# Small stages of a four-layer graph kernel written out, its sort done by compare steps, and identity rows written by POOL

## The edit

The hardware loops of `edge_out`, `graph_conv`, `quantile_out` and `gru` are written out in Python, so that PE reads the graphs in place; the staging copies go (only `quantile_out` keeps its sum on POOL). PE's order puts the next round's transposes ahead of this round's products. `edge_out` takes the last 64 hidden columns of two graphs in one transpose and one product. The sort becomes a network of maxima and minima over half of the pairs at a time. In `gru` the order of the engines is new, with a third buffer for `xT` and a second for `msgT`. POOL writes the identities of `neighbours` in four copies; in `edge_mlp` POOL's last subtraction is split into two.

```diff
# neighbours
-            sp.wait_ge(hot_in, 16 * 12)
-            for half in range(2):
-                rows = slice(A_ROW[half], A_ROW[half] + HALF)
-                sp.dma_start(moving[rows, half].rearrange("p c l b j -> p (c l b) j"),
-                             t.eyeb[rows, rows].unsqueeze(1).broadcast_to([HALF, HID, HALF])).then_inc(hot_in, 16)
             body(CH // 2 - 1)
...
+            gp.wait_ge(hot_in, 16 * 12)
+            for half in range(2):
+                rows = slice(A_ROW[half], A_ROW[half] + HALF)
+                for c in range(2):
+                    gp.tensor_copy(moving[rows, half, c].rearrange("p l b j -> p (l b) j"),
+                                   t.eyeb[rows, rows].unsqueeze(1).broadcast_to([HALF, HID // 2, HALF])).then_inc(set_gp, 1)
# edge_mlp
-                    link(gp.tensor_tensor(out=t.hm[:, flat(g), :].rearrange("p o h -> p (o h)"), in0=rv[:], in1=part[:], op=ALU.subtract))
+                    for hm, at in ((t.hm_wide, slice(0, P)), (t.hm_rest, slice(P, HID))):
+                        link(gp.tensor_tensor(out=hm[:, flat(g), :].rearrange("p o h -> p (o h)"), in0=rv[:, at], in1=part[:, at], op=ALU.subtract))
# edge_out
-                gp.tensor_tensor(out=stage[:, p], in0=t.hm[:, bass.ds(j * N, N)], in1=nil[:], op=ALU.add).then_inc(staged, 1)
...
+            def turn(j, p):
+                at_least(pe, copied, 2 * (j - 1))
+                for a in range(2):
+                    g = N * j + 2 * a
+                    for q in range(2):
+                        pe.transpose(hTp[:, p, 2 * q + a], t.hm_wide[:, g + q], t.eye[:])
+                    last = pe.transpose(hTp[:, p, 4 + a], t.hm_rest[:, g:g + 2].rearrange("p g h -> p (g h)"), t.eye[:])
                 last.then_inc(turned, 1)
+
+            def product(j, p):
                 pe.wait_ge(copied, 2 * (j + 1))
...
+                for a in range(2):
+                    at = 2 * C * a
+                    pe.matmul(y[:, p, at:at + 2 * C], hT[:, p, 2, a], w2two[:].rearrange("p q c -> p (q c)"),
+                              start=a == 0, stop=False, skip_group_check=True)
+                    for q in range(2):
+                        last = pe.matmul(y[:, p, at + C * q:at + C * q + C], hT[:, p, q, a], w2[:], start=False, stop=True,
+                                         skip_group_check=True)
                 last.then_inc(made, 1)
...
+            turn(0, 0)
+            for j in range(B // N):
+                if j + 1 < B // N:
+                    turn(j + 1, (j + 1) % 2)
+                product(j, j % 2)
# graph_conv
-                gp.tensor_tensor(out=hstage[:, p], in0=hn[:, bass.ds(j * N, N)], in1=nil[:, :, 0:C], op=ALU.add).then_inc(staged, 1)
-                at_least(gp, made_z, j - 1)
-                gp.tensor_tensor(out=astage[:, p], in0=t.adjT[:, bass.ds(j * N, N)], in1=nil[:], op=ALU.add).then_inc(staged, 1)
...
-                    last = pe.matmul(zp[:, p, g * C:(g + 1) * C], astage[:, p, g], yw[:, p, g], start=True, stop=True)
+                    last = pe.matmul(zp[:, p, g * C:(g + 1) * C], t.adjT[:, N * j + g], yw[:, p, g], start=True, stop=True)
# sort_columns (HALVES = 2, PART = 16 pairs)
+        MERGES = [(size, dist) for size in (2, 4, 8, 16, 32, 64, 128) for dist in (64, 32, 16, 8, 4, 2, 1) if dist < size]
...
-                    for p in range(2):
-                        count(dve.max(top[:, p, 8 * r:8 * r + 8], rest[:, p]))
-                    if r < 15:
-                        settle()
-                        for p in range(2):
-                            count(dve.match_replace(rest[:, p], top[:, p, 8 * r:8 * r + 8], rest[:, p], LOW))
...
+                for n, (size, dist) in enumerate(MERGES):
+                    dst = S[:, pairs, 1:P + 1] if n == len(MERGES) - 1 else (even, odd)[n % 2][:]
...
+                    for d in range(2 if size < P else 1):
+                        for k, op in enumerate((ALU.max, ALU.min)):
+                            dve.tensor_tensor(out=b[:, d, k ^ d], in0=a[:, d, 0], in1=a[:, d, 1], op=op).then_inc(work, 1)
+                            done += 1
+                    src = dst
# gru, order of PE (turn: transposes of x; first, second: the message MLP; messages: A @ m)
-                gp.tensor_tensor(out=stage[:, p], in0=t.xs[:, bass.ds(j * N, N)], in1=nil[:], op=ALU.add).then_inc(staged, 1)
...
+            for j in range(ROUNDS):
+                if j + 1 < ROUNDS:
+                    first(j + 1)
+                if j + 2 < ROUNDS:
+                    turn(j + 2)
+                gates_of(j, j % 2, 0)
+                if j + 1 < ROUNDS:
+                    second(j + 1)
+                gates_of(j, j % 2, 1)
+                if j + 1 < ROUNDS:
+                    messages(j + 1)
```

More of the change, by code:

```diff
@@ L575, in _ @@
             sp.wait_ge(adj_in, 16)
[L577 to L581, removed]
-                for p in range(2):
-                    body(2 * i + p, p)
         @block.gpsimd
         def _(gp):
[L587 to L592, removed]
-                gp.tensor_tensor(out=stage[:, p], in0=t.hm[:, bass.ds(j * N, N)], in1=nil[:], op=ALU.add).then_inc(staged, 1)
-            rounds(gp, body)
+            gp.memset(w2two[:], 0.0).then_inc(set_gp, 1)
@@ L615, in _ @@
-            rounds(pe, body)
+                at_least(pe, work, 2 * (j - 1))
+                for a in range(2):
+                    at = 2 * C * a
+                    pe.matmul(y[:, p, at:at + 2 * C], hT[:, p, 2, a], w2two[:].rearrange("p q c -> p (q c)"),
+                              start=a == 0, stop=False, skip_group_check=True)
+                    for q in range(2):
+                        last = pe.matmul(y[:, p, at + C * q:at + C * q + C], hT[:, p, q, a], w2[:], start=False, stop=True,
+                                         skip_group_check=True)
@@ L620, in body @@
                 act.wait_ge(turned, j + 1)
[L621 to L625, removed]
+                at_least(act, made, j - 1)
+                act.copy(hT[:, p, 0:2].rearrange("p q a k -> p (q a k)"), hTp[:, p, 0:4].rearrange("p x k -> p (x k)")).then_inc(copied, 1)
+                act.copy(hT[:, p, 2].rearrange("p a k -> p (a k)"), hTp[:, p, 4:6].rearrange("p x k -> p (x k)")).then_inc(copied, 1)
+            rounds(act, B // N, body)
             act.wait_ge(ready, 1)
@@ L645, in body @@
                                        in1=y[:, p, 0:N * C].rearrange("p (g c) -> p g c", g=N), op=ALU.add))
-            rounds(dve, body)
+            rounds(dve, B // N, body)
             link = chain(dve, work, 2 * (B // N))
@@ L651, in rounds @@
 def rounds(eng, n, body):
-    for j in range(2):
-        body(j, j)
-    with eng.Fori(1, n // 2) as i:
-        for p in range(2):
-            body(2 * i + p, p)
+    for j in range(n):
+        body(j, j % 2)
 def at_least(eng, sem, v):
@@ L743, in body @@
                 last.then_inc(made_x, 1)
-                if not (isinstance(j, int) and j == 0):
-                    neighbours_sum(j - 1, 1 - p)
-            rounds(pe, ROUNDS, body)
+            pe.wait_ge(work, 10)
+            turn(0, 0)
+            for j in range(ROUNDS):
+                if j + 1 < ROUNDS:
+                    turn(j + 1, (j + 1) % 2)
+                product(j, j % 2)
+                if j > 0:
+                    neighbours_sum(j - 1, (j - 1) % 2)
             neighbours_sum(ROUNDS - 1, (ROUNDS - 1) % 2)
@@ L819, in sort_columns @@
 def sort_columns(nc, t):
-    TURNS = PAIRS // 2
-    LOW = -3.0e38
+    HALVES = 2
+    PART = PAIRS // HALVES
+    FOUR = PAIRS // 4
     with ExitStack() as ctx:
@@ L826, in sort_columns @@
         sem = lambda n: ctx.enter_context(nc.semaphore("s_" + n))
[L827 to L834, removed]
+        xcol = sb("xcol", [P, PAIRS, P], F32)
+        even, odd = sb("even", [P, PART, P], F32), sb("odd", [P, PART, P], F32)
@@ L846, in sort_columns @@
-        XPER = 5
-        known = lambda v: isinstance(v, int)
+        XPER, PARTS_OUT = 5, 16 * 6
         block = ctx.enter_context(nc.Block())
[L850 to L856, removed]
+        MERGES = [(size, dist) for size in (2, 4, 8, 16, 32, 64, 128) for dist in (64, 32, 16, 8, 4, 2, 1) if dist < size]
+        COMPARES = [4 if size < P else 2 for size, _ in MERGES]
@@ L858, in _ @@
+        PER = sum(COMPARES) + 2
         @block.sync
         def _(sp):
-            def body(i, q):
-                sp.wait_ge(xsplit, XPER * (i + 1))
+            for n in range(FOUR):
+                sp.wait_ge(xsplit, XPER * (n + 1))
                 for p in range(2):
[L863 to L866, removed]
@@ L867, in _ @@
-            turns(sp, body)
+                    for s in range(3):
+                        sp.dma_start(t.x_rows[8 * n + p:8 * n + 8:2, s].rearrange("a c k -> c a k"),
+                                     xparts[C * p:C * p + C, n % 2, s]).then_inc(parts_out[n % 2], 16)
             for q in range(2):
-                sp.wait_ge(parts_out[q], 16 * 4 * (TURNS // 2))
```

(226 more changed lines are left out.)

142 lines of the change are left out of this document (57 added, 85 removed).

## The computation

```python
# layer 0: network on edges
h  = relu((x @ W1a)[:, :, None, :] + (x_i - x_j) @ W1b + b1)       # j, k
hm = einsum('bjkh,bjk->bjh', h, adj > 0)                            # h: 192
x  = layernorm(x + hm @ W2 + deg[..., None] * b2)
# layer 1: graph convolution
X  = batchnorm(x) @ W + b
x  = layernorm(x + leaky_relu((I - sqrt(d) A rsqrt(d)) @ X))
# layer 2: weighted quantiles over each node's (thinned) neighbours, then an MLP
sv = sort(where(valid, x, big), axis=2); agg = sum_tau w_tau * interpolate(sv, tau)
x  = layernorm(x + mask * (relu((x + agg) @ W1 + b1) @ W2 + b2))
# layer 3: message passing into a GRU cell
m  = relu(relu(x @ W1 + b1) @ W2 + b2); msg = relu(A @ m)
gi, gh = msg @ W_ih + b_ih, x @ W_hh + b_hh
r, z = sigmoid(i_r + h_r), sigmoid(i_z + h_z); n = tanh(i_n + r * h_n)
x  = layernorm(x + (1 - z) * n + z * x)
```

## The kernel as it stood

| what | value |
|---|---|
| time, median of 3 (lowest, highest) | 3475.05 us (3460.77, 3480.82) |
| profiled execution: time, span | 3484.23 us, 3481.7 us |
| busy: PE, DVE, ACT, POOL | 2602.9, 2814.3, 2162.1, 386.7 us |
| sort: L968 MAX8 x512, L972 MATCH_REPLACE8 x480 | 123.2 us, 128.8 us |
| first pair matmul of `edge_mlp` (L534) | at 315.23 us |
| PEclk of the 40 slices | 8888999999999995555555579999899999975676 |

### Its profile

One profiled execution on the slowest core, in us unless ns is written; L12 is line 12 of the kernel. 1 busy time (PEld: TensorE's weight loads), 2 busy tenths in 40 slices (PEclk: granted clock), 3 DMA queues, 4 the chain that ended last, 5 costly groups with the idle time before them and its releaser, 6 DMA issues. The chain is left out here.

```text
span 3481.7 us, 104297 instructions
## 1 busy us (share of the span) xinstructions
PE 2602.9 (75%) x39008; PEld 1821.7 (52%) x39008; DVE 2814.3 (81%) x4112; ACT 2162.1 (62%) x2510; POOL 386.7 (11%) x452
## 2 busy tenths in 40 slices
PE   4666999999999997653000049999999999985663
PEld 2333666666666665432000037777777777764331
DVE  9666999999999992355698979999999999975235
ACT  4666888888888882102300059999999999961111
POOL 5000111111111112123111110000000000001000
PEclk8888999999999995555555579999899999975676
DMA  3785434344343431000000000000000000010000
GB/s 111 192 204 152 103 92 104 92 101 99 94 103 91 103 89 74 0 2 0 9 11 9 7 6 7 7 6 6 6 7 6 6 6 6 6 54 3 3 0 24
DMA packets 365764, 173.84 MB, mean 50 GB/s; under 512 B 313073, under 2 KB 354866, under 8 KB 365106
## 3 DMA queue, kind: packets, MB, share of 16 engines
q1 hardware_dynamic: 365714, 173.17, 19.8%
HBM read 72.31 MB, written 42.99 MB: 33 GB/s over the span
## 5 line engine op out<-in xcount | busy, mean ns | idle before, releaser
L490 DVE TENSOR_SCALAR cmps<-bank 128x1024 bf16<-128x1024 f32 x768 | 940.6, 1225 | 82.3 <-PE bank L534 42.4
L534 PE MATMUL bank<-home,still 128*128 128x512 bf16 x3072 | 914.9, 379 | 23.6 <-DMA home<-u_rows 22.4
L472 ACT ACTIVATE cmps<-bank 128x1024 bf16<-128x1024 f32 x768 | 787.2, 1025 | 199.9 <-PE bank L534 199.6
L510 PEld LDWEIGHTS red<-one_v,cmps 128*128 128x128 bf16 x12288 | 527.0, 96 | 351.9 <-issue 0.8
L1056 ACT ACTIVATE q_above<-q_diff,q_tiny 128x1024 bf16<-128x1024 f32 x512 | 586.9, 1147 | 28.4 <-PE q_diff L1133 28.4
L1093 DVE TENSOR_TENSOR q_clips<-q_clips,q_apart 128x4096 bf16<-128x4096 bf16 x256 | 585.1, 2286 | 18.4 <-ACT q_clips L1061 9.8
L1161 PEld LDWEIGHTS q_aggp<-gaps,q_clips 128*128 128x128 bf16 x16384 | 505.2, 97 | 140.4 <-issue 61.2
L1061 ACT CAST q_clips<-q_cnt 128x1024 bf16<-128x1024 f32 x512 | 528.0, 1031 | 52.3 <-PE q_cnt L1148 46.5
L510 PE MATMUL red<-one_v,cmps 128*128 128x4 bf16 x12288 | 526.4, 165 | 0.6 <-DVE cmps L490 0.3
L1161 PE MATMUL q_aggp<-gaps,q_clips 128*128 (+1 forms) x16384 | 510.4, 165 | 19.1 <-DVE q_clips L1099 18.9
L1099 DVE TENSOR_SCALAR q_clips<-q_clips 128x6144 bf16<-128x6144 bf16 x256 | 448.6, 1753 | 0.0
(11 more groups left out here) (254 smaller groups left out, 2679.4 us busy)
## 6 DMA issues: line engine op xcount, KB each, us to landing
still<-away SPq DMA_DIRECT2D x128, 384.0 KB
still<-v_rows SPq DMA_DIRECT2D x128, 144.0 KB
weights<-wstage SPq DMA_DIRECT2D x16, 768.0 KB, 6.0
one_v<-weights SPq DMA_DIRECT2D x64, 192.0 KB, 2.8
u_rows<-ustage SPq DMA_DIRECT2D x16, 576.0 KB, 5.2
v_rows<-vstage SPq DMA_DIRECT2D x16, 576.0 KB, 7.3
home<-u_rows SPq DMA_DIRECT2D x256, 36.0 KB
home<-in_adjT SPq DMA_DIRECT2D x2, 4096.0 KB, 16.5
```

Of the source, the lines that this page charges most:

```text
L472: act.activation(cmps[:, n % CMPS].rearrange("p l (h j) -> p h l j", h=2), bank[:, n % RING], ACT.Sign).then_inc(signed, 1)
L490: dve.tensor_scalar(cmps[:, n % CMPS].rearrange("p l (h j) -> p h l j", h=2), bank[:, n % RING], 0.0, None, ALU.is_gt).then_inc(compared, 1)
L510: last = pe.matmul(red[:, 4 * h:4 * h + 4], cmps[:, n % CMPS, l], one_v[:, p, h], start=False, stop=True, skip_group_check=True)
L534: last = pe.matmul(bank[:, n % RING, half], still[0:DEPTH[half], p, half, n], moving[0:DEPTH[half], half, c, :, b], start=True, stop=True)
```

## Timing with the edit

The kernel now needs 12.6% less time.

| what | before | after |
|---|---|---|
| median (lowest, highest) | 3471.6 us (3460.8, 3480.8) | 3034.4 us (3029.2, 3035.8) |
| ratio, 95% interval | | 0.8739 (0.871 to 0.8767) |
| span of the profiled execution | 3481.7 us | 3027.4 us |

The account below looks back on a forecast made before the run. The two large pair loops fill DVE and PE and stay, so the kernel's end moves by what the other stages lose one after another: 155 + 45 + 20 + 65 + 5 + 20 = 310 us, giving 3165 us, range 3100 to 3225.

Parts of the forecast that it names:

- six stages one after another: Sort 155, edge network's output 45, graph convolution 20, GRU 65, quantile output 5, first stage 20: 310 us less in sum.
- The step that failed most: Edge network's output: transposes and products each fall from 8 to 6; 5.2 us over 16 rounds, 45 us less.
- only 5 us were forecast: Quantile output: the stage gives 5 us.
- most of its waits: GRU, PE busy 65% at 0.74 clock: a round of 13.3 us falls to about 9, 65 us less.
- Graph convolution: Graph convolution, 5.6 us a round with POOL staging and slowed DVE, gives 20 us.
- POOL's splitting 15 us of damage: Sort: POOL's splitting beside DVE adds perhaps 15 us.
- 215 us for the new sort: Sort: both halves 150 us, about 50 for filling, gaps, splits and casts, 15 for POOL; 155 us less.
- The identity transfers: First stage: two identity transfers, 24576 pieces of 128 bytes, lie in the way of the stores; without them 20 us less.
- The other side: Every strided compare 2.5 times as slow, other stages gain nothing: sort 437 us, kernel 3540 us; chance of slower 0.02.

## Review

### Why the prediction was wrong, and where it held

**The direction and the parts held.** The forecast was that the time would come from six stages one after another, with the two large loops untouched. The stages' gains add up to the whole difference (454.3 us in the two profiled executions), and the quantile loop moved by only 1.9 us, to the slower side. The edge network's large loop, with POOL's last subtraction split in two, took 1010.4 us from its first product to the next stage's mark, where it had taken 1009.6.

**The main cause of the outcome.** The kernel went from 3471.6 to 3034.4 us. Of the 454.3 us between the two profiled spans, 180.6 came from the sort (406.8 to 226.2 us; 41.2 of them from moving ACT's fills behind its copies, the rest with the compare network) and 256.9 from the four stages that were written out. There the new order of the engines' work, in the GRU with its added buffers, did more than the shorter code: with the code written out and read in place but the earlier order and buffers put back, the kernel took 3212.8 us, and the four stages lost 185.8 of their 256.9 us again (161.1, if the quantile output is taken at the 81.3 us it had in another run of that order).

**The step that failed most: PE was priced at half clock.** For the edge network's output (`edge_out`) the forecast counted fewer transposes and products, issued a round ahead of ACT's copies, and took 5.2 us a round instead of 8, a gain of 45 us; 95.6 came. With the earlier order put back a round took 5.06 us and the stage 105.9, so the forecast's size is met there, but by coincidence: that run still left PE a pause of 0.95 us in each round, which the forecast had taken off, and PE's own work was 4.1 us at a granted clock of 0.50. Five extra products a round in that pause, with the same wait for ACT, brought the clock to 1.00 and the stage to 77.4 us. Issuing the next round's transposes ahead, which takes the pause away as well, brought it to 58.2, with 1.95 us a round. So, counted in this sequence, the gain of 95.6 us is 47.9 for the code, 28.5 for the clock and 19.2 for the pause. The Trainium skill says in "TensorE: Matmul & The Clock Gate", Part 1, that "the default state is throttled, and activity releases the throttle"; the rise from 0.50 to 1.00 on added work agrees with it.

**The same omission in the other stages.** For the quantile output only 5 us were forecast, with no reason given, and it gave 26.7. With the earlier order it ran at 0.50 and took 106.0 us; in another run the very same code was granted 0.89 and took 81.3. The GRU was to lose "most of its waits", 65 us, and gave 91.5. With its earlier order and buffers it took 268.9 us, where it had taken 270.7 before the change, so staging was worth under 2 us. A round then lasted 13.7 us, of which PE was busy 9.2 (140.5 of 210 us) and waited for ACT or DVE 4.6, at four places. In the changed kernel a round lasts about 7.8 us: PE is busy 6.1 of them (86.3 of 110 us), waits 1.7, only for the messages' copy, and its clock is 0.94 instead of 0.74. So about 2.9 us a round came from waits and 3.1 from a shorter busy part; the forecast took 4.3 off as waits and left the busy part at its old clock.

**Graph convolution: two terms where one was counted.** 20 us were forecast, 43.1 came. The code without staging alone was worth 29.8: with it gone and the order as before the stage took 126.0 us. PE had waited 1.55 us a round for POOL's copy, about 24.7 us in 16 rounds, and that wait is gone. DVE's subtraction fell from 1053 to 425 ns and the operation behind it from 754 to 424, but DVE had waited for PE in each round as well, so what this gave the stage was not shown. The other 13.3 us came with the order. DVE, busy 44.2 of 52 us, sets the pace now, and PE was granted 0.61 there.

**The sort: the base was read wrong, and two errors partly cancelled.** The forecast let the sort begin at 1664 us and last 371. DVE's first instruction of the stage is at 1634.4, and it then waits 43.6 us for ACT, which fills identity rows for 42 us ahead of its copies; the stage lasts 406.8 us. The change puts these fills behind the copies. Putting them first again cost 41.2 us. On the other side the forecast gave POOL's splitting 15 us of damage. The undisturbed second half took 71.6 us (1593.07 to 1664.64) where 75 were forecast from the durations for 256 and 4096 elements. The first half took 109.4 (1481.40 to 1590.79), so 37.8 were lost: its compares took 1677 ns while POOL was splitting, until 1544.4 us, and 686 right after. The forecast's 215 us for the new sort became 226, and its gain of 155 became 180.6 because the base was 36 us longer than read.

**The identity transfers: right in size.** 20 us were forecast from the DMA engines' share and the stores behind the two transfers. The first product came 19.5 us earlier (315.23 to 295.73), and with the two DMAs put back alone it came 18.1 us later again and the kernel took 3050.2 us. There the two transfers held SP for 13.4 us and the issue of the next store for 9.4.

**The other side.** The fear that every strided compare would take 2.5 times as long came true only beside POOL's splits: 1677 ns for 512 elements there, 2.4 times the 687 without them. The forecast had reckoned 690.

### What to carry to other kernels

Where PE's row shows a high busy share and a granted clock of 0.5, price the stage a second time at full clock: if a change takes the small wait out of each round, the busy time itself can halve (here from 4.1 to 1.95 us a round in `edge_out`; in `graph_conv`, where DVE sets the pace, PE got only to 0.61). Read the start of a stage from the barrier and not from the first busy engine, and look at what the first wait there is for; 41 us of this sort were an order of instructions on ACT. Before work is put beside DVE on POOL, look for a row of the same operation with POOL idle and one with POOL at the kind of work it will do: its splits slowed DVE's compares 2.4 times, its fill of constants not at all.

### What the runs showed of the hardware

- More work on PE made a stage faster: 80 added products of 512 columns cut `edge_out` from 105.9 to 77.4 us, with the granted clock at 1.00 instead of 0.50.
- Before the change PE was busy in 85.7 of 100 us of `edge_out`, with a wait of about 1.15 us a round, and the clock stayed at 0.50 throughout. In `quantile_out` with the earlier order PE was busy 62.9 of 70 us at 0.50, and the same code had 0.89 in another run: 106.0 and 81.3 us. What made the difference was not shown.
- A DVE compare of 512 float elements took 687 ns alone, 1677 beside POOL's splits and 686 beside a POOL fill of constants. POOL's own split operations grew too: the first two took 1.27 and 1.16 us before DVE's compares began, the same two 1.59 and 1.48 beside them. The Trainium skill says in "SBUF — State Buffer", section "SBUF: two separate sides", that a DVE operation with two SBUF inputs and a GpSimd operation that reads SBUF exclude each other for the whole instruction (GpSimd is POOL); both rows growing together, and the compares at 686 ns beside a fill that only writes, agree with it.
- The sort's first compare of each half, which reads and writes single elements 16 bytes apart, took 1090 ns for 512 elements in the undisturbed half, where the others of that size took 687; what makes it so was not tried.
